# Regrouping when the rows of the second layer norm are prepared inside an attention loop

**Profile.** One profiled execution on the slowest core, in us unless ns is written; L12 is line 12 of the kernel. 1 busy time (PEld: TensorE's weight loads), 2 busy tenths in 40 slices (PEclk: granted clock), 3 DMA queues, 4 the chain that ended last, 5 costly groups with the idle time before them and its releaser, 6 DMA issues. The chain is left out here.

```text
span 1830.0 us, 24948 instructions
## 1 busy us (share of the span) xinstructions
PE 1679.6 (92%) x9107; PEld 1368.3 (75%) x9107; DVE 1196.3 (65%) x2574; ACT 713.6 (39%) x1411; POOL 566.9 (31%) x436
## 2 busy tenths in 40 slices
PE   6889989999999999979964999999979999999996
PEld 4678877888866888857753888888746666898986
DVE  5776578764434656535666898999967634667673
ACT  2223333434323234424124566666511212445452
POOL 3211021000000003311351666666500021677764
PEclk8899999999999999989986999999989999999999
DMA  6000000010010000101016122122120013565553
GB/s 213 4 1 1 1 1 1 1 47 1 1 46 1 1 13 18 58 12 52 24 35 235 53 64 73 61 76 62 52 85 24 23 48 117 123 169 148 146 127 35
DMA packets 72913, 102.91 MB, mean 56 GB/s; under 512 B 14668, under 2 KB 53720, under 8 KB 72536
## 3 DMA queue, kind: packets, MB, share of 16 engines
q1 hardware_dynamic: 58840, 82.81, 13.7%
q0 software_dynamic: 12288, 17.31, 5.2%
q10 hardware_dynamic: 1664, 1.18, 0.2%
HBM read 77.19 MB, written 23.47 MB: 55 GB/s over the span
## 5 line engine op out<-in xcount | busy, mean ns | idle before, releaser
L1678 POOL DMA_INDIRECT k_xe<-rows_dram,idx x64 | 83.3, 1301 | 203.6 <-DVE idx L2467 134.5
L2532 POOL DMA_INDIRECT out<-k_eo,idx x64 | 117.3, 1832 | 75.4 <-DVE k_eo L2624 60.8
L1411 PE MATMUL d_pO<-d_sp,d_raw 128*128 128x257 f32 x512 | 116.0, 384 | 2.7 <-ACT d_raw L1258 2.7
L1411 PEld LDWEIGHTS d_pO<-d_sp,d_raw 128*128 128x128 f32 x512 | 96.9, 192 | 17.5 <-ACT d_raw L1258 3.5
L61 PE MATMUL b_pO<-b_vh,b_ph 128*128 128x256 f32 x302 | 89.7, 297 | 14.5 <-DVE b_pl L650 14.5
L535 ACT ACTIVATE b_p<-b_pS,b_nmax 128x2048 f32<-128x2048 f32 (+14 forms) x32 | 40.6, 1269 | 158.1 <-DVE b_nmax L668 158.1
L62 PE MATMUL b_pO<-b_vh,b_pl 128*128 128x256 f32 x302 | 87.0, 288 | 0.0
L63 PE MATMUL b_pO<-b_vl,b_ph 128*128 128x256 f32 x302 | 86.9, 288 | 0.0
L1821 ACT ACTIVATE g_dlm<-g_cumb,g_cs 128x128 f32<-128x128 f32 x256 | 78.4, 392 | 5.0 <-DMA g_cumb<-cum_dram 5.0
L331 POOL TENSOR_TENSOR b_hw<-b_hs,wr 128x1024 f32<-128x1024 f32 x8 | 19.6, 2450 | 178.2 <-DVE b_hs L601 178.1
L61 PE MATMUL k_po<-k_wh,k_hh 128*128 128x256 f32 x256 | 72.4, 283 | 2.1 <-issue 2.1
(11 more groups left out here) (472 smaller groups left out, 5270.8 us busy)
## 6 DMA issues: line engine op xcount, KB each, us to landing
g_cumb<-cum_dram SPq DMA_DIRECT2D x32, 512.0 KB, 3.9
k_wf<-in_WgT SPq DMA_DIRECT2D x16, 512.0 KB
k_wf<-in_WuT SPq DMA_DIRECT2D x16, 512.0 KB
k_wf<-in_WdT SPq DMA_DIRECT2D x16, 512.0 KB
rows_dram<-h_hx SPq DMA_DIRECT2D x32, 136.0 KB, 3.7
x<-in_x SPq DMA_DIRECT2D x8, 512.0 KB, 10.4
d_w<-in_w SPq DMA_DIRECT2D x4, 1024.0 KB, 6.2
uT_dram<-d_ug SPq DMA_DIRECT2D x16, 256.0 KB, 2.4
```

The costliest lines, as they stand in the source:

```text
L1411: last = nc.tensor.matmul(pO[:, t % 2, 0:PW], raw[e][:, t * P:(t + 1) * P], proc[e], start=e == 0, stop=e == E - 1)
L1678: nc.gpsimd.indirect_dma_start(out=m.xe[:, e % 2, t, :], out_offset=None, in_=m.rows, in_offset=bass.IndirectOffsetOnAxis(ap=column(m, e, ...
L2532: nc.gpsimd.indirect_dma_start(out=out, out_offset=bass.IndirectOffsetOnAxis(ap=column(m, e, t), axis=0), in_=eo[:, e % 2, t, :], in_offse ...
```

**Timings so far.**

| | before |
|---|---|
| median of 3 runs | 1838.43 us (1831.78 to 1840.12) |
| the profiled execution | 1831.78 us, span 1830.0 us |
| PE busy | 1679.6 us (92%) |
| DVE busy | 1196.3 us (65%) |
| ACT busy | 713.6 us (39%) |
| POOL busy | 566.9 us (31%) |

**Computes.**

```python
h = _layernorm(x, axis=-1) * (1 + ca) + sa
x = x + ga * attention(h)                       # keep = j >= i - 16, softmax over the kept keys
h = _layernorm(x, axis=-1) * (1 + cb) + sb      # prepared for batch 0 while the attention of batch 1 runs
xn = h / max(norm(h), 1e-12) * sqrt(256) * gamma_x   # the same
x = x + gb * soft_mixture(xn)
```

**Change tried.** The sixteen tiles are taken as eight pairs. Pairs 0 to 3 enter in steps 24 to 27, one a step; pairs 4 and 5 enter together in step 28, and 6 and 7 together in step 29. Centring no longer stands between the maxima of the score blocks: the centring and the modulation of a pair now run back to back on VectorE at the end of a step, after the update. The sums of squares on ScalarE move ahead of `high` of the fourth block of probabilities. The clamp of the sums moves behind the update too. The operations and their sizes are the same.

```diff
--- before.py
+++ after.py
@@ -191,11 +191,10 @@
         mods_at = [-1, -1, 0, 0, 1, 1, 2, 2, 3]
         GATED_AT = 2
         SQUARES_AT, HALF_AT, TURN_AT = 9, 19, 27
-        ROWS_AT = 22
-
-        def tiles_of_step(n):
-            q = n - ROWS_AT
-            return range(2 * q, 2 * q + 2) if 0 <= q < NTB // 2 else range(0)
+        pairs_at = {24: [0], 25: [1], 26: [2], 27: [3], 28: [4, 5], 29: [6, 7]}
+
+        def pairs_of(n):
+            return pairs_at.get(n, [])
 
         def jobs_of(n):
 
@@ -572,13 +571,14 @@
                     if e:
                         act.wait_ge(s["squared"], e)
                     nc.scalar.activation(junk[:], m.se[:, e], ACT.Square, accum_out=ss[:, e:e + 1]).then_inc(s["squared"], 1)
+                for q in pairs_of(n - 1):
+                    for t in (2 * q, 2 * q + 1):
+                        act.wait_ge(s["row_normed"], t + 1)
+                        if t:
+                            act.wait_ge(s["row_squared"], t)
+                        nc.scalar.activation(junk[:], m.xn[t], ACT.Square, accum_out=ssx[:, t:t + 1]).then_inc(s["row_squared"], 1)
                 for job in probs[EARLY:]:
                     high(job)
-                for t in tiles_of_step(n - 1):
-                    act.wait_ge(s["row_normed"], t + 1)
-                    if t:
-                        act.wait_ge(s["row_squared"], t)
-                    nc.scalar.activation(junk[:], m.xn[t], ACT.Square, accum_out=ssx[:, t:t + 1]).then_inc(s["row_squared"], 1)
 
         @block.vector
         def _(dve):
@@ -657,8 +657,6 @@
                 for g in range(blocks[n]):
                     dve.wait_ge(s["s_ready"], blocks_to[n] + g + 1)
                     nc.vector.reduce_max(part[:, n % 2, g:g + 1], pS[:, bank[n] + g * GW:bank[n] + g * GW + width(n, g)], axis=AX).then_inc(s["part_done"], 1)
-                    for t in tiles_of_step(n - 1)[g:g + 1]:
-                        centre(t)
                 dve.wait_ge(s["part_done"], blocks_to[n + 1])
                 nc.vector.reduce_max(top[:, two], part[:, n % 2, 0:blocks[n]], axis=AX).then_inc(s["top_done"], 1)
                 dve.wait_ge(s["along"], own_q(n)[0] + 1)
@@ -722,26 +720,27 @@
                 nc.vector.scalar_tensor_tensor(out=m.se[:, e], in0=m.se[:, e], scalar=ss[:, e:e + 1], in1=gamma[:],
                                                op0=ALU.mult, op1=ALU.mult).then_inc(s["embedded"], 1)
 
-            def centre(t):
+            def modulate(q):
+
                 dve.wait_ge(half_powed, 1)
-                nc.vector.scalar_tensor_tensor(out=m.xn[t], in0=m.x[:, t, :], scalar=m.mean[:, t:t + 1], in1=m.mod[:, 0, CB, :],
-                                               op0=ALU.subtract, op1=ALU.mult).then_inc(s["row_centred"], 1)
-
-            def modulate(t):
-                dve.wait_ge(s["row_centred"], t + 1)
-                nc.vector.scalar_tensor_tensor(out=m.xn[t], in0=m.xn[t], scalar=m.rstd[:, t:t + 1], in1=m.mod[:, 0, SB, :],
-                                               op0=ALU.mult, op1=ALU.add).then_inc(s["row_normed"], 1)
-
-            def clamp(tiles):
-                dve.wait_ge(s["row_squared"], tiles[-1] + 1)
-                some = ssx[:, tiles[0]:tiles[-1] + 1]
-                nc.vector.tensor_scalar(some, some, 1e-24, None, ALU.max).then_inc(s["row_clamped"], 1)
-
-            def finish_row(t):
-                dve.wait_ge(s["row_powed"], t // 2 + 1)
+                for t in (2 * q, 2 * q + 1):
+                    nc.vector.scalar_tensor_tensor(out=m.xn[t], in0=m.x[:, t, :], scalar=m.mean[:, t:t + 1], in1=m.mod[:, 0, CB, :],
+                                                   op0=ALU.subtract, op1=ALU.mult).then_inc(s["row_centred"], 1)
+                for t in (2 * q, 2 * q + 1):
+                    dve.wait_ge(s["row_centred"], t + 1)
+                    nc.vector.scalar_tensor_tensor(out=m.xn[t], in0=m.xn[t], scalar=m.rstd[:, t:t + 1], in1=m.mod[:, 0, SB, :],
+                                                   op0=ALU.mult, op1=ALU.add).then_inc(s["row_normed"], 1)
+
+            def clamp(q):
+                dve.wait_ge(s["row_squared"], 2 * q + 2)
+                nc.vector.tensor_scalar(ssx[:, 2 * q:2 * q + 2], ssx[:, 2 * q:2 * q + 2], 1e-24, None, ALU.max).then_inc(s["row_clamped"], 1)
+
+            def rows_normed(q):
+                dve.wait_ge(s["row_powed"], q + 1)
                 dve.wait_ge(s["gx_done"], 1)
-                nc.vector.scalar_tensor_tensor(out=m.xn[t], in0=m.xn[t], scalar=ssx[:, t:t + 1], in1=gx,
-                                               op0=ALU.mult, op1=ALU.mult).then_inc(s["row_done"], 1)
+                for t in (2 * q, 2 * q + 1):
+                    nc.vector.scalar_tensor_tensor(out=m.xn[t], in0=m.xn[t], scalar=ssx[:, t:t + 1], in1=gx,
+                                                   op0=ALU.mult, op1=ALU.mult).then_inc(s["row_done"], 1)
 
             stats(0)
             dve.wait_ge(s["qk_in"], 64)
@@ -763,19 +762,19 @@
                     key_part(0)
                 if n + 1 < NT:
                     maxima(n + 1)
-                if tiles_of_step(n - 2):
-                    clamp(tiles_of_step(n - 2))
                 for p in range(1, NGR):
                     if normed_at[p] == n:
                         normalise(p)
                 for job in probs[EARLY:]:
                     low(job)
-                for t in tiles_of_step(n):
-                    modulate(t)
-                for t in tiles_of_step(n - 2):
-                    finish_row(t)
+                for q in pairs_of(n - 2):
+                    rows_normed(q)
                 if n >= 0:
                     update(n)
+                for q in pairs_of(n - 1):
+                    clamp(q)
+                for q in pairs_of(n):
+                    modulate(q)
                 for p in range(1, NGR):
                     if key_part_at[p] == n:
                         key_part(p)
```

**Estimate beforehand.** The prediction took TensorE to bound steps 25 to 31, almost without a gap. It summed 10 + 6 - 3 = 13 us slower, on 1838.4, and forecast 1851 us, with a range of 1842 to 1859.

**Effect.** The kernel now needs 0.85% more time.

| | before | changed |
|---|---|---|
| median | 1838.43 us (5 runs, 1831.78 to 1840.12) | 1852.34 us (5 runs, 1850.44 to 1852.77) |
| the profiled execution | 1831.78 us, span 1830.0 | 1852.55 us, span 1850.8 |

The changed kernel is slower: the ratio is 1.0085, 95% interval 1.0062 to 1.0108. The kernel before moves by itself between 1831 and 1840 us from one execution to the next, with a mean granted clock of 0.964 over the execution of 1831.52 us and of 0.959 over that of 1839.19 us, and the profiled one was among the shortest, so the two traces differ by more (20.8 us of span) than the medians (13.9 us).

The account below looks back on a forecast made before the run.

Parts of the forecast that it names:

- The end of the step: Steps 27 to 30: centring and modulation between update and low half of job "e" delay TensorE, 10 us lost; none in 25, 26.
- The squares: Steps 27 to 30: sums of squares ahead of the fourth high half delay TensorE's last product, 7.3 us, counted as 6.
- The overlap of the two delays: Late steps: only the first delay counts, partly hidden, and early gain is larger; about 1842 us; chance within 0.5% 0.26.
- The early gain: Steps 22 and 23: VectorE, full there, loses this work; most of TensorE's 2.0 and 1.1 us waits go, about 3 us.

**Why the prediction came out right in its total, and where its steps did not.**

**The main cause.** The regrouping put VectorE and ScalarE work ahead of what TensorE was waiting for, in the last steps of an attention loop that TensorE bounds. TensorE's waits there grew by 14.0 us, and in or behind the waits its clock fell, which cost about 7 us more. With centring and modulation put behind the maxima, the squares put behind the fourth high half, and the late start with double pairs left as it was, the kernel took 1832.87 us against 1833.86 us of the kernel before: the two places are the whole loss within the measurement, and the late start with double pairs is none of it.

**The end of the step: right.** The prediction counted 10 us for the centring and modulation that now stand between the update and the low half of the extra job, from passes of 0.87 us for two tiles. That job, a block of slot embeddings, opens steps 27 to 30. TensorE's wait for its low half went from 2.5 to 11.6 us, by 9.1 us. Step by step the waits are 2.07, 2.15, 3.65 and 3.73 us, where they were 0.53, 0.72, 0.73 and 0.57. No such loss came in steps 25 and 26, as forecast. With this work alone put behind the maxima, the kernel took 1836.72 us and the loop became 14.9 us shorter, of which 10.0 us are the wait; the rest goes with the clock.

**The squares: right in kind, somewhat too large.** The prediction counted 6 us for the sums of squares ahead of the fourth high half. The wait went from 0.5 to 5.4 us, by 4.9 us. In steps 29 and 30, with four squares of 0.61 us each, it came almost whole (2.11 and 2.24 us); in steps 27 and 28, with two squares, slack hid most of it (0.16 and 0.54 us). With the squares alone put back the wait fell to 0.6 us and the kernel took 1843.06 us.

**The overlap of the two delays: it did not come.** The prediction's strongest case against itself was that the second delay would hide behind the first. With the squares put back, the wait for the extra job's half stayed at 11.5 us; with centring and modulation moved, the wait behind the squares stayed at 5.0 us. The two add up.

**The early gain: wrong in size.** The prediction counted 3 us from taking the work out of steps 22 and 23, from waits of TensorE of 2.0 and 1.1 us that it placed there. From the exponential of tile 22 to that of tile 26 the trace has 44.5 us before (284.69 to 329.23) and 44.0 us after (284.97 to 328.94), so 0.6 us came. Both waits stand at the start of step 24. The shorter one, for the probabilities, fell from 1.12 to 0.20 us. A third in step 23, for a low half of probabilities, which was not counted, fell from 0.96 to 0.18 us. The longer one, for the low half of the keys, stayed: 1.80 us, where it had been 2.05. That half stands behind a reduction of 1.20 us and other work that the change does not touch, right after the update; the update and TensorE both came earlier together, so the wait stayed. Behind that wait TensorE was 2.1 us ahead, counted from the exponential of tile 22. Then the granted clock had a mean of 0.57 from 306 to 310 us, which at full work is 4 x 0.43 = 1.7 us (an estimate), and most of the gain was gone. The step that failed is taking a wait that stands beside the removed work for a wait on that work. That the lower clock took the rest is read from the rows; no run isolates it, since the one that tried put its matmuls a step too early.

**The clock: not in the sum at all.** The prediction treated a wait of TensorE as costing its own length. With the late waits filled by matmuls whose results nobody uses, the delays stayed, the clock stayed full from 340 to 420 us, and the loop took 135.1 us in place of 142.2 us. With 14 more such matmuls, which stood in no wait, the filled kernel took 1845.49 us beside 1852.11 us of the unfilled one. That is 6.6 to 7.2 us. The Trainium skill, "TensorE: Matmul & The Clock Gate", section "What's actually happening", says that the clock is gated to half unless recent activity of the engine releases it; the trace agrees, as the 4 us behind the wait for the low half of the keys show a mean of 0.57. The Trainium skill, "TensorE: Matmul & The Clock Gate", section "HAM oscillation — how this bites in real kernels", describes a loop in which a wait in every pass brings the engine back to the low clock every time. The trace agrees in part: the clock fell in or right behind waits of 2.15, 3.65, 3.73 and 2.24 us, which gives the means of 0.86, 0.93 and 0.78 from 360 to 420 us, and it stayed full behind those of 2.07 and 2.11 us.

**Why 1851 us was still near 1852.34 us.** The terms as measured are 9.1 + 4.9 - 0.6 + 7.2 = 20.6 us, against 13 us forecast, and they account for nearly all of the 21.3 us by which the loop grew between the two traces (20.8 us of span). That the total came out is luck, for the base made up for the miss: 13 us were added to the median, 1838.43 us, while the profiled execution of the kernel before took 1831.78 us, and further runs of it have medians of 1833.86 and 1836.66 us. The total agrees because a missing term met a base that later runs put lower; side by side the medians differ by 15.5 us (1852.11 against 1836.66 us). Why the kernel before spreads from 1831 to 1840 us stays open.

**What to carry to other kernels.**

When work moves on a helper engine, ask of each new place what the bounding engine needs next from that engine, and read the slack there from its wait. Here the same work cost 21 us of the loop at the end of the step and ahead of the fourth high half, and 0.2 us behind the maxima and behind the fourth high half. In a loop that TensorE fills like this one, reckon with more than the length of a new wait: here 14 us of waits brought 7 us of lower clock, and the granted clock of the stretch is the row that tells.

**What was not expected of the hardware.**

Filling a wait with matmuls of no use made the kernel faster: 137 matmuls of 256 columns in bf16, started about 0.11 us apart (31 in 3.55 us), lengthened the delays by next to nothing (14.2 us of loss left, beside 14.0 us of added waits) and saved 7.2 us of the loop. The length of a wait did not alone decide whether the clock fell. Behind the wait of 2.05 us in step 24 the kernel before kept 1.00; behind 1.80 us at the same place the changed kernel fell to 0.57, and behind its 2.07 us in step 27 it kept 1.00. Behind 2.15 us in step 28 it fell, to 0.50 from 362 to 364 us. The fall in step 24 is no chance of one trace: in all seven traces of kernels with the new schedule the clock from 306 to 310 us has a mean of 0.57 to 0.77.
